# A two-layer field-interaction kernel: a third buffer of products, and another order of VectorE's work before the coefficient sums

## The diff under test

The products get a third buffer (block t uses t % 3; the rings of values that share memory with the buffers are laid out anew). VectorE's order ahead of the sums becomes: residue 0 of W2, block 2's first piece, residues 1 and 2, block 2's second piece, residues 3 and 4, block 3's first piece, residues 5 and 6, block 3's second piece, block 4's first piece. Block 4's second piece stays behind the sums. Block 2's input is loaded between the two parts of W2, and VectorE waits for it ahead of the first residue.

```diff
+SLOTS_OF_PRODS = 3
...
-            load_x(2, 0, 16, x_loaded[2])
+                if part == 0:
+                    load_x(2, 0, 16, x_loaded[2])
...
-                slot = t % 2
+                slot = t % SLOTS_OF_PRODS
...
-            for m, (j0, j1) in enumerate(W2_PARTS):
-                dve.wait_ge(w2_hi_ready, m + 1)
-                nc.vector.tensor_tensor(w2_lo[:, j0:j1, :], w2_raw[:, j0:j1, :], w2_hi[:, j0:j1, :].bitcast(F32),
-                                        ALU.subtract).then_inc(w2_lo_ready, 1)
+
+            def residues(m0, m1):
+                for m in range(m0, m1):
+                    j0, j1 = W2_PARTS[m]
+                    dve.wait_ge(w2_hi_ready, m + 1)
+                    nc.vector.tensor_tensor(w2_lo[:, j0:j1, :], w2_raw[:, j0:j1, :],
+                                            w2_hi[:, j0:j1, :].bitcast(F32), ALU.subtract).then_inc(w2_lo_ready, 1)
+
+            def piece_products(t, i):
+                if t >= SLOTS_OF_PRODS:
+                    dve.wait_ge(filled, BLOCK_FILL[t - SLOTS_OF_PRODS] + (i + 1) * (FILLS // 2))
+                products(t, *PIECES[i])
...
-                for i, (g0, g1) in enumerate(PIECES):
-                    dve.wait_ge(filled, BLOCK_FILL[t - 2] + (i + 1) * (FILLS // 2))
-                    products(t, g0, g1)
-
-            for t in (2, 3):
-                block_products(t)
+                for i in range(len(PIECES)):
+                    piece_products(t, i)
+
+
+            dve.wait_ge(x_loaded[2], 16)
+            residues(0, 1)
+            piece_products(2, 0)
+            residues(1, 3)
+            piece_products(2, 1)
+            residues(3, 5)
+            dve.wait_ge(x_loaded[3], 16)
+            piece_products(3, 0)
+            residues(5, 7)
+            piece_products(3, 1)
+            dve.wait_ge(x_loaded[4], 16)
+            piece_products(4, 0)
...
-            block_products(4)
+            piece_products(4, 1)
```

More of the change, by code:

```diff
@@ L142, in ring @@
             return hi, lo
+        prods = [None] * SLOTS_OF_PRODS
+        (h0, l0), (h1, l1) = ring(3), ring(4)
+        with h0 as value_hi[3], l0 as value_lo[3], h1 as value_hi[4], l1 as value_lo[4]:
+            pass
+        prods[0] = sb("prods0", [128, GB, PAIRS])
+        prods[1] = sb("prods1", [128, GB, PAIRS])
         (h0, l0), (h1, l1) = ring(0), ring(1)
@@ L147, in build @@
             pass
[L148 to L152, removed]
+        prods[2] = sb("prods2", [128, GB, PAIRS])
         h0, l0 = ring(2)
@@ L514, in fill @@
                         last = nc.tensor.matmul(bank(n + r)[0:out_rows, i * WIDTH:(i + 1) * WIDTH],
-                                                prods[t % 2][rows, g, columns], x_diag[t % 2][rows, :, g, :],
+                                                prods[t % SLOTS_OF_PRODS][rows, g, columns], x_diag[t % 2][rows, :, g, :],
                                                 start=True, stop=True)
@@ L518, in fill @@
                             last.then_inc(filled, 1)
-            pe.wait_ge(ones_set, 2)
+            pe.wait_ge(ones_set, SLOTS_OF_PRODS)
             def moments_of(t):
@@ L605, in _ @@
                           diag_first.rearrange("p (b r) -> p b r", b=TB)).then_inc(diag_loaded[BLOCKS], 16)
-            act.wait_ge(ones_set, 2)
+            act.wait_ge(ones_set, SLOTS_OF_PRODS)
             nc.scalar.activation(warm[:, :], prods[1][:, 0, CONST:CONST + 1], ACT.Copy)
```

## The computation

```python
def _cin_layer(x_prev, x0, W, b):
    return jnp.einsum('bik,bjk,hij->bhk', x_prev, x0, W) + b[None, :, None]
x1 = _cin_layer(inputs, inputs, W1, b1)
x2 = _cin_layer(x1, inputs, W2, b2)
res = jnp.concatenate([x1, x2], axis=1)
return jnp.sum(res, axis=-1)
```

## Where the time went without the edit

| | |
|---|---|
| runs before | 97.71 us median of 3 (97.69 to 98.96) |
| profiled execution | 98.03 us, its span 96.2 us |
| granted TensorE clock | 1.0 |
| TensorE (PE) busy | 91.0 us (95%) |
| VectorE (DVE) busy | 75.1 us (78%) |
| ScalarE (ACT) busy | 66.9 us (70%) |
| GpSimd (POOL) busy | 32.5 us (34%) |
| chain that ended last | PE 62%, DVE 21%, ACT 13%, issue 1% |

### Profiler output for the unedited kernel

The page is one execution under the profiler, slowest core; times in us unless marked ns, Lnnn a source line. Parts: engine busy times, 40 slices in busy tenths (PEclk is TensorE's granted clock), DMA queues, the critical chain, the costliest instruction groups (busy, mean ns, idle before and its releaser), DMA issues.

```text
span 96.2 us, 3253 instructions
## 1 busy us (share of the span) xinstructions
PE 91.0 (95%) x1351; PEld 89.7 (93%) x1351; DVE 75.1 (78%) x198; ACT 66.9 (70%) x137; POOL 32.5 (34%) x72
## 2 busy tenths in 40 slices
PE   5999999999999999994899999999999999999990
PEld 5999999999999999993899999999999999999980
DVE  0699957799999999999999999301689959993600
ACT  4207679999995766699167766768999569980521
POOL 5000000010834992049999990000059800000000
PEclk9999999999999999999999999999999999999999
DMA  2998997160000005339954744000009643123111
GB/s 57 276 309 323 360 332 206 53 166 12 10 0 0 0 7 108 113 68 203 222 142 136 148 132 106 8 0 7 0 20 187 81 104 72 45 66 122 35 55 55
DMA packets 6730, 10.45 MB, mean 109 GB/s; under 512 B 1898, under 2 KB 4975, under 8 KB 6618
## 3 DMA queue, kind: packets, MB, share of 16 engines
q1 hardware_dynamic: 4908, 8.15, 30.5%
q0 software_dynamic: 1344, 1.65, 7.9%
q10 hardware_dynamic: 464, 0.44, 1.9%
HBM read 6.76 MB, written 0.52 MB: 76 GB/s over the span
## 4 chain that ended last, share of the span: by engine, by line
PE 62%; DVE 21%; ACT 13%; issue 1%
PE ps L514 31%; PE ps L589 8%; PE ps L587 8%; PE ps L588 8%; DVE s L242 6%; ACT d L633 5%; PE ps L500 5%; ACT moments L617 4%; ACT w_hi L629 4%; DVE prods L410 3%; PE ps L574 3%; DVE s L255 3%; DVE s L250 2%; DVE prods L402 2%; DVE s L240 1%; DVE coef_lo_a L482 1%
## 5 line engine op out<-in xcount | busy, mean ns | idle before, releaser
L514 PEld LDWEIGHTS ps<-x_diag,prods 64*92 64x92 f32 (+1 forms) x1024 | 44.8, 163 | 2.2 <-issue 2.2
L514 PE MATMUL ps<-x_diag,prods 64*92 64x54 f32 (+1 forms) x1024 | 45.2, 246 | 1.5 <-DVE coef_lo_a L482 1.5
L617 ACT ACTIVATE moments<-ps 105x432 f32<-105x432 f32 (+1 forms) x64 | 30.9, 526 | 18.1 <-PE ps L514 18.1
L492 DVE TENSOR_TENSOR value_lo<-moments,value_hi 126x768 fp32r<-126x768 f32 (+3 forms) x20 | 15.9, 846 | 8.0 <-ACT value_hi L656 7.9
L587 PE MATMUL ps<-value_hi,coef_hi 126*128 126x256 f32 (+3 forms) x62 | 17.9, 289 | 0.0
L588 PE MATMUL ps<-value_lo,coef_hi 126*128 126x256 f32 (+3 forms) x62 | 17.5, 283 | 0.0
L656 ACT ACTIVATE value_hi<-moments 126x768 fp32r<-126x768 f32 (+3 forms) x20 | 14.3, 759 | 0.9 <-PE ps L589 0.6
L410 DVE TENSOR_TENSOR prods<-x_ring 128x672 f32<-128x672 f32 (+1 forms) x17 | 13.7, 803 | 0.0
L588 PEld LDWEIGHTS ps<-value_lo,coef_hi 126*128 126x128 f32 (+3 forms) x62 | 11.9, 192 | 0.1
L587 PEld LDWEIGHTS ps<-value_hi,coef_hi 126*128 126x128 f32 (+3 forms) x62 | 11.9, 192 | 0.1
L402 DVE TENSOR_TENSOR prods<-x_ring 128x448 f32<-128x448 f32 (+1 forms) x17 | 9.9, 584 | 2.1 <-DMA x_ring<-x_ext 2.1
(11 more groups left out here) (58 smaller groups left out, 106.2 us busy)
## 6 DMA issues: line engine op xcount, KB each, us to landing
x_ring<-x_ext SPq DMA_DIRECT2D x7, 288.0 KB, 3.8
x_diag<-x_cols SPq DMA_DIRECT2D x24, 54.0 KB, 2.1
w_raw<-w_t SPq DMA_DIRECT2D x1, 896.0 KB, 8.9
w_raw<-w_t SPq DMA_DIRECT2D x1, 768.0 KB, 7.4
out_t<-res SPq DMA_DIRECT2D x4, 128.0 KB, 1.7
inner<-moments POOLq DMA_DIRECT2D x9, 49.0 KB, 4.0
inner<-moments SPq DMA_DIRECT2D x9, 49.0 KB
u_raw<-w_t SPq DMA_DIRECT2D x1, 384.0 KB, 7.3
```

The lines of the kernel that those rows point to most:

```text
L492: nc.vector.tensor_tensor(value_lo[v % RING][0:rows, 0:n, :], values(c, u0, u1), value_hi[v % RING][0:rows, 0:n, :].bitcast(F32), ALU.subtract
L514: last = nc.tensor.matmul(bank(n + r)[0:out_rows, i * WIDTH:(i + 1) * WIDTH], prods[t % 2][rows, g, columns], x_diag[t % 2][rows, :, g, :] ...
L617: nc.scalar.activation(moments[t // 4][0:rows, MC * half:MC * (half + 1), b0:b0 + NB_BANK], bank(n)[0:rows, 0:PER_BANK * WIDTH].rearrange( ...
```

## On the chip

The edit saved 1.0% of the run time.

The changed kernel takes 96.64 us (median) against 97.70 us before: ratio 0.9896, 95% interval 0.9866 to 0.9925, some 1.1 us less. Run once more beside the experiments, the ratio was 0.9893, with an interval that just takes in 1 (0.9783 to 1.0003). Ratios are of undisturbed executions, which leaves out the one trace of the first run with all W2 residues ahead of the products (109.81 us; that order was run a second time) and three executions, 97.5 to 97.8 us at a granted clock of 1.0, of the kernel with the piece between the halves of the sums.

A forecast was written before the change was run, and what follows sets the result against it. TensorE was taken to bound the kernel, with one wait of 1.51 us for VectorE ahead of block 4. Sum: 97.71 - 1.51 + 0.1 to 0.2, or 96.3 us, range 95.9 to 97.2.

The forecast's parts named there:

- What bounds the kernel: Around the change TensorE works from stage to stage and stops once, 1.51 us between the transposes and block 4.
- the residues would start at about 42.6 us and the whole gap close: Two coefficient residues, 0.6 us each, are written by 43.8 us, before the transposes end at 44.46; 1.51 us can go.
- the mixing: Ahead of the sums, block 2's products fill 1.2 us of VectorE's idling between W2 residues, part of the piece's 1.98 us.
- The price of the piece ahead of the sums: 1.98 us more of VectorE, partly paid: sums start at 28.2 to 28.8 us and end 0.2 to 0.8 after 40.48.
- The loss of 0.1 to 0.2 us: Ahead of the transposes: TensorE starts them at 40.86 us, so 0.4 us of the sums' delay is free; this loss remains.
- the idle time ahead of the first residue: VectorE's wait for ScalarE's W2 copies before the first W2 residue, 1.0 us of 2.2 us, was to stay.
- The size: Whole kernel: from 97.71 us to 96.3 us, range 95.9 to 97.2; chance 0.88 of a change within 2%.
- the later W2 residues would stay ahead of TensorE: In the W2 stage, the later residues keep ahead of TensorE, which takes 1.9 us for each four fields.
- block 2's input, needed by VectorE earlier, might land too late: Before the first W2 residue: input lands near 16 us instead of before 13.98, shifting VectorE's work to the sums by 2 us.
- The way to slower: Block 2's input lands late, and TensorE waits before the transposes for more than the change saves: 98.2 us.

## Review

### Why the prediction was right, and where its account was short

The main cause of the 1.1 us: one piece of block 4's products (2.0 us of VectorE) went from behind the coefficient sums to ahead of their second half, into time that VectorE had lost between W2's residues by waiting for ScalarE's copies; so the first coefficient residues were written before the transposes ended, and TensorE's only wait in mid-kernel, 1.51 us ahead of block 4, fell to none. Block 4's start lies 14.8 us behind block 2's, which is TensorE's own work there, instead of 16.4 us. Of these 1.6 us a part, 0.4 us between two traces whose first blocks began at the same time, was lost again ahead of block 2.

- What bounds the kernel: TensorE, with one gap in which it waits for VectorE's coefficient residues. Right: after the change 96% of the chain that ended last is TensorE's, and block 4 starts at 44.43 instead of 45.97 us.
- That the residues would start at about 42.6 us and the whole gap close: right, 42.46 us, and 42.88 us in a second trace of the changed kernel, without a wait in either.
- That the mixing, products of blocks 2 and 3 put between the W2 residues, pays for the piece: right, and more strictly than was said. The order of residues and products changed alone gave a ratio of 0.997 (0.9916 to 1.0023). The moved piece without it gave 1.0185 (1.0073 to 1.0296) and, run again, 1.026 (1.0177 to 1.0344). What the account lacked is a pinned point: the second half of the sums can't start before ScalarE has copied TensorE's last W2 product (29.7 to 30.7 us in these traces). The kernel before passed that point only 0.4 us late. With the mixing alone VectorE reached it early and stood 1.58 us; block 4 still came 16.2 us behind block 2. With the mixing and the third buffer, but the piece put back behind the sums, the ratio was 0.9972 (0.9917 to 1.0026). With the piece put just at that point, between the halves of the sums, the kernel could not be told from the whole change (0.9871, 0.9825 to 0.9916).
- The price of the piece ahead of the sums, forecast as sums that start and end 0.2 to 0.8 us later: right at its lower end. From the first W2 residue to the start of the sums VectorE took 14.26 us in both traces of the changed kernel, 14.06 before. The sum of the terms, 1.98 us less 1.2 us of idle time, gives only the upper end: the stretch of the seven residues itself shrank by 1.8 us (5.74 to 3.94), as a residue that waited came 0.93 us behind the one before it, and one that didn't 0.6 us.
- The loss of 0.1 to 0.2 us that was put on TensorE for it: this term was wrong. TensorE took up the transposes 11.3 us behind block 2's start, as before, in both traces. That the sums ended at 40.26 us, even ahead of the 40.48 of before, is luck of that execution: the idle time ahead of the first residue, forecast to stay at 1.0 us, was 0.39, and the residue started at 13.30 instead of 13.98, as TensorE's first block began 0.76 us earlier and ScalarE's copies with it. In the second trace, where that block began as late as before, the idle time was 0.94 us, the residue started at 14.15 and the sums ended at 40.90 us.
- The size: a fall of 1.4 us was forecast (96.3 us, range 95.9 to 97.2) and 1.06 us measured (96.64). The gap closed in full, and the stretch from block 2's to block 4's start shrank by 1.57 us. But TensorE was slower ahead of it, a term that the forecast put at nothing: from its first block's start to block 2's it took 23.97 us before, 24.76 and 24.33 in the two traces of the changed kernel, and 24.06 to 24.51 in the four other kernels with block 2's input loaded earlier, with a pause or a slower pace at the same place in block 1. With the first block begun at the same time (5.62, before 5.61), block 4 started 1.20 us earlier (44.77, before 45.97), which is near the 1.06 measured; in the other trace, 1.54 us shorter than before (96.49 and 98.03), a first block that began 0.76 us earlier made good the 0.79 us lost up to block 2. That the earlier load is the cause is not shown: there is one trace without it, and no run that changed it alone.
- That the later W2 residues would stay ahead of TensorE: right, it has no wait for them. That block 2's input, needed by VectorE earlier, might land too late did not come true: in both traces what released the first residue was ScalarE's copy, 0.39 and 0.94 us after VectorE was ready.
- The way to slower, sums delayed by some 2 us, was priced at 98.2 us, half a microsecond over before. The kernel with the piece moved and no mixing had much of that delay, 1.78 us of waiting ahead of the transposes, though from another cause, and was 1.9% and 2.6% slower than before in two runs: behind the wait the transposes ran at a granted clock of 0.54 and took 6.52 us instead of 3.60. The price left the clock out.

### What to carry to other kernels

Before counting idle time of an engine as gain, look for the points ahead that its list is pinned to by another engine: filling the idle time pays only as far as work is moved from behind such a point to ahead of it, and the fill and the move may each be worth nothing alone. An order that leaves TensorE waiting should be priced with the clock that may follow: here a wait of 1.78 us cost 2.9 us more behind it, while waits of 1.3 to 1.5 us at another place cost nothing more. And read a gain of a microsecond from more than one pair of executions, and from the same starting point.

### What the runs showed of the hardware

A wait of TensorE of 1.78 us, after 11.3 us of unbroken matmuls, was followed by transposes at a granted clock of 0.54: 1.2 GHz for most of the 6.52 us, and 1.00, which is 2.4 GHz, again when block 4's matmuls began. Waits of 1.51, 1.32 and 1.29 us in other kernels, behind the transposes, left the clock of the work after them at 1.00. The Trainium skill, in "TensorE: Matmul & The Clock Gate", Part 1, says that the throttled state is the default and that activity releases it; the run agrees in that the clock was back at 1.00 from 48.8 us on, after the transposes had kept the engine at work without a pause.

The stretch ahead of the change is not steady: in seven traces block 2 started between 29.06 and 30.13 us. The same 20 matmuls at TensorE's start took 3.86 to 4.63 us, and in one trace of the changed kernel TensorE paused 0.49 us in the middle of block 1 with no releaser that the profile shows.
